# Last layer's routed sides of 24, 16 and 16 graphs, with the places of steps and tiles set anew

## Chip, cores and metric

The kernel runs on one core of one Trainium2 chip. The metric is device time in microseconds. It is one program with an instruction stream for each engine: TensorE (PE), VectorE (DVE), ScalarE (ACT), GpSimd (POOL) and SyncE (SP, which issues DMAs).

## The reference

64 graphs of 128 nodes with 128 features pass through four layers. Each layer adds a graph mixer and then a mixture of eight experts to the running sum, each of them fed with a layer norm:

```python
x = x + _L0_gnn_ref(_layernorm(x, axis=-1), adj, ...)   # dense attention with two small layers behind it
x = x + _L0_ffn_ref(_layernorm(x, axis=-1), ...)        # top 2 of 8 experts, gelu, hidden 512
x = x + _L1_gnn_ref(...)                                # masked attention
x = x + _L1_ffn_ref(...)                                # top 1 of 8 experts, with a capacity
x = x + _L2_gnn_ref(...)                                # additive attention
x = x + _L2_ffn_ref(...)                                # top 2 of 8 experts, relu, hidden 512
x = x + _L3_gnn_ref(...)                                # four edge scores, picked by adj
x = x + _L3_ffn_ref(...)                                # top 2 of 8 experts, gelu, hidden 256
```

## The kernel before

**Halves and mixes.** The graphs are worked on in halves of 8 graphs (1,024 tokens, two blocks of four graphs). A layer has 8 halves; half h = 8k + n is number n of layer k, so the last layer has halves 24 to 31. For each half a class (`Mix0` to `Mix3`) yields the steps of one engine. In the last layer these are, on PE, the transposes of the normed input, four score products (s0 to s3), the transposes of the softmax, the attention product, the transposes and gate products of the routing, and the ranks (`Mix3.pe`). VectorE has the residual (sum of the experts' rows), the norm, the kinds and picks of edges, the maxima of the softmax, a second norm (send), the choice of experts, and the rows' places (slots). Two halves are under way at any time, since each buffer is used by every second half.

**Routing.** When a half's slots are known, POOL scatters its normed rows to a DRAM buffer sorted by expert (`route_pool`, L488: 16 indirect DMAs for two choices). A set of halves routed together is a side. Once all halves of a side have scattered, its rows are read back in tiles of 128 rows, each of one expert (`Stream`, `Tiles`). A tile on PE is `up` (L974, products into hid) and `down` (L986, into xy); every fourth tile has row transposes first (L964). ACT makes the hidden values (L1055), VectorE copies the weights (L1100) and adds the bias to the results (L1107). SP loads rows (L1155) and stores results to expert_rows (L1161). In the next layer POOL gathers a half's rows by `gather_pool` (L506: 16 indirect DMAs) once the side that holds the half is stored whole. After the last layer the same is done by the class `Finish`: gathers, residual, store of the output; these are F0 to F6 below.

**Sides.** `SIDE` gives the side of each half, `None` for the last half of the last layer, which is not routed: it runs through all eight experts (`Dense`, L1016, L1029) and has its answer kept by the choices. A side of t tokens in a layer with c choices has t·c/128 + 7 tiles: in the last layer 39, 55 and 39.

**Order.** No engine picks its work at run time. `Woven.run` merges the generators of an engine by the number that each step yields, and the instructions are written in that order. A step of half h is placed at `h + x + PACE[k](x)` (`Half.at`, `PACE` interpolated over `KNOTS`); the tiles of a side lie evenly in a window of `WINDOWS`, counted in halves from the layer's start; `RELOAD` places the load of the next layer's expert weights on SP, `DENSE_WINDOWS` the unrouted half's products, and `FINISH` the gather (POOL) and the residual (VectorE) of each half after the last layer. ACT's store of that half's output lies 0.05 behind the residual:

```python
def at(self, x):
    return self.h + x + float(np.interp(x, KNOTS, PACE[self.k]))
...
def due(self, n):
    return self.start + 0.01 + (self.end - self.start - 0.04) * (n - self.t0) / self.n
```

So these numbers set orders alone, and semaphores set the times. POOL's steps are the gather of a half at x = -0.5 and its scatter at 2.82 (2.63 in layer 0). SP's loads of x stand at -1.7 and wait until the residual of the half two before has freed the buffer.

Of the kernel before, what the change touches and what calls it, by code (L numbers as in the profile page):

```python
# [43 lines left out]
TOPK = [2, 1, 2, 2]  # L44

SIDE = [[0, 0, 1, 1, 1, 2, 2, 2], [0, 0, 1, 1, 1, 2, 2, 2], [0, 0, 1, 1, 1, 2, 2, 2], [0, 0, 1, 1, 1, 2, 2, None]]
SIDES = [max(s for s in side if s is not None) + 1 for side in SIDE]
ROUTED = sum(s is not None for side in SIDE for s in side)
DENSE = [n for n in range(HALVES) if SIDE[-1][n] is None]  # L50
STREAM = np.cumsum([0] + SIDES).tolist()
FIRST = [[side.index(s) for s in range(n)] for n, side in zip(SIDES, SIDE)]
LAST = [[HALVES - 1 - side[::-1].index(s) for s in range(n)] for n, side in zip(SIDES, SIDE)]
# [51 lines left out]
class Half:  # L105
# [410 lines left out]
def block_rows(ap, block):  # L516
# [2 lines left out]

WINDOWS = [[(5.363, 7.097), (7.381, 9.191), (10.834, 12.101)],
           [(5.204, 7.161), (7.471, 9.064), (10.258, 12.231)],
           [(5.257, 7.728), (7.75, 9.952), (10.028, 12.683)],
           [(5.301, 7.028), (7.498, 9.573), (9.74, 11.967)]]
RELOAD = [12.718, 12.526, 12.835]

KNOTS = np.arange(-1.75, 3.51, 0.25)
PACE = [[-0.204, -0.376, -0.342, -0.482, -0.651, 0.037, -0.174, -0.003, -0.024, -0.238, 0.014, -0.026, -0.069, -0.038, 0.014, -0.027, -0.048, 0.168, 0.179, 0.422, 14.598, 16.47],
# [1639 lines left out]
```

How the kernel before makes its waits and increments, by code:

```python
    def wait(self, n):  # L167
        self.eng.wait_ge(self.sem, n)
# [22 lines left out]
def sends_landed(eng, S, T, u):  # L191
    if T.old:
        eng.wait_ge(S[f"sent{u}"], sent(T, T.n // 2))
# [6 lines left out]
def norm_dve(v, S, T, R, chain, start, end, x, eps, shifted, out, ready, B=None):  # L202
# [30 lines left out]
    yield from done(v.tensor_tensor(b["g"], b["y0"], b["y0"], ALU.mult))  # L233
    yield from done(v.scalar_tensor_tensor(b["r0"], b["g"], -NEWTON / P, b["ve"], ALU.mult, ALU.mult))
    yield from done(v.scalar_tensor_tensor(b["y1"], b["r0"], NEWTON_ONE, b["y0"], ALU.add, ALU.mult))
    yield from done(v.tensor_tensor(b["g"], b["y1"], b["y1"], ALU.mult))
    yield from done(v.scalar_tensor_tensor(b["r1"], b["g"], -0.5 / P, b["ve"], ALU.mult, ALU.mult))
    yield from done(v.scalar_tensor_tensor(b["rstd"], b["r1"], NEWTON_TWO, b["y1"], ALU.add, ALU.mult))
    v.scalar_tensor_tensor(b["shift"], b["sum"], -0.5, b["rstd"], ALU.mult, ALU.mult).then_inc(S[shifted], 1)
    yield T.at(start + step * time.up())
    if T.k in ALL_BY_ACT:
        return
    v.wait_ge(S[shifted], T.half)
    u = T.us[0]
    if ready == "send_ready":
        sends_landed(v, S, T, u)
# [11 lines left out]
def ln_apply_act(a, S, T, out, x, shifted, ready, B):  # L258
    a.wait_ge(S[shifted], T.half)
    for u in T.us if T.k in ALL_BY_ACT else T.us[-1:]:
        if ready == "send_ready":
            sends_landed(a, S, T, u)
# [22 lines left out]
def route_transpose_pe(pe, S, T, R):  # L286
    if T.h:
        pe.wait_ge(S["ranks_read"], min(T.half - 1, ROUTED))
    if T.h + 1 < LAYERS * HALVES and (T.h + 1) // HALVES == 3:
```

## Time and profile before

| | us |
|---|---|
| median of 3 runs | 1858.64 |
| lowest and highest of them | 1852.02, 1866.58 |
| the profiled execution | 1849.67 |
| its span, from the first to the last instruction | 1847.9 |
| PE busy in the span | 1568.4 |
| VectorE busy | 1279.2 |
| ScalarE busy | 1157.5 |
| POOL busy | 1080.3 |

### The profile page before, as it was taken

The numbers are of one execution on the slowest core, as the hardware profiler recorded it, in microseconds if no ns is written. First come the engines' busy times: TensorE is split into PE (matmuls) and PEld (weight loads), VectorE is DVE, ScalarE is ACT, GpSimd is POOL, SyncE is SP. The second block draws the span as 40 slices with busy tenths as digits, with TensorE's granted clock in tenths as the row PEclk, the third lists the DMA queues.
The fourth block names the chain that finished last, engine by engine and source line by source line (L and its number), as shares of the span: only waits on it lengthen the run. The fifth ranks groups of instructions, "written<-read, shape, count | busy, mean of one in ns | idle before, by whom it ended". The sixth has DMA issues, their size and how long they took to land.

```text
span 1847.9 us, 42805 instructions
## 1 busy us (share of the span) xinstructions
PE 1568.4 (85%) x12116; PEld 1439.9 (78%) x12140; DVE 1279.2 (69%) x5208; ACT 1157.5 (63%) x3470; POOL 1080.3 (58%) x1012
## 2 busy tenths in 40 slices
PE   3666699899979998999779789899989977868898
PEld 3455589898858997879669688899989977768876
DVE  5788877867584557776867768655857677866544
ACT  2455577766747765667557557677767756757552
POOL 3146643473678227765577688646367437776675
PEclk8677799999979998999979889999989989979999
DMA  5311231332234327342332643343343254344553
GB/s 150 113 45 64 75 120 59 105 115 78 81 118 123 100 69 228 116 135 60 106 96 94 208 128 101 102 132 104 96 139 111 79 167 142 118 137 127 166 164 98
DMA packets 248136, 211.06 MB, mean 114 GB/s; under 512 B 37585, under 2 KB 202082, under 8 KB 247906
## 3 DMA queue, kind: packets, MB, share of 16 engines
q1 hardware_dynamic: 208738, 130.67, 23.9%
q0 software_dynamic: 27648, 56.68, 10.1%
q10 hardware_dynamic: 11520, 20.98, 3.1%
q8 instruction: 104, 1.70, 0.4%
q14 instruction: 126, 1.03, 0.2%
HBM read 117.23 MB, written 90.96 MB: 113 GB/s over the span
## 4 chain that ended last, share of the span: by engine, by line
PE 59%; ACT 10%; DVE 10%; POOL 8%; issue 7%; DMA 3%; SPq 1%; ACTq 1%; DVEq 0%; POOLq 0%
PE hid L974 18%; PE xy L986 17%; PE ps L705 9%; POOL sb_yin L506 5%; ACT sb_x_hT L1055 3%; POOL routed_rows L488 3%; PE xy L964 2%; ACT sb_pr L734 2%; PE ps L681 2%; PE ps L690 2%; PE ps L303 2%; PE xy L1029 2%; PE hid L1016 2%; DVE sb_stats L222 1%; DVE sb_xw L614 1%
## 5 line engine op out<-in xcount | busy, mean ns | idle before, releaser
L1055 ACT ACTIVATE sb_x_hT<-hid,sb_wall 128x128 f32<-128x128 f32 x1798 | 522.8, 378 | 316.5 <-PE hid L974 311.7
L488 POOL DMA_INDIRECT routed_rows<-sb_send,sb_slot x432 | 445.9, 1032 | 320.2 <-DVE sb_slot L477 194.6
L506 POOL DMA_INDIRECT sb_yin<-expert_rows,sb_slot_y x432 | 426.6, 987 | 223.3 <-issue 128.0
L986 PE MATMUL xy<-sb_wall,sb_x_hT 128*128 x3596 | 504.4, 281 | 36.8 <-ACT sb_x_xT L1048 18.5
L974 PE MATMUL hid<-sb_x_xT,sb_x_w 128*128 128x128 f32 x3596 | 504.0, 281 | 20.7 <-DVE sb_x_w L1100 12.8
L986 PEld LDWEIGHTS xy<-sb_wall,sb_x_hT 128*128 128x128 f32 x3596 | 446.7, 193 | 56.0 <-issue 54.2
L974 PEld LDWEIGHTS hid<-sb_x_xT,sb_x_w 128*128 128x128 f32 x3596 | 457.7, 197 | 30.0 <-issue 18.0
L1100 DVE COPY sb_x_w<-sb_wall 128x512 f32 (+1 forms) x516 | 217.7, 427 | 295.3 <-PE hid L974 275.0
L1107 DVE TENSOR_TENSOR sb_x_y<-xy,sb_b 128x128 f32<-128x128 f32 x516 | 114.1, 281 | 72.5 <-PE xy L986 69.6
L681 PE MATMUL ps<-sb_const,sb_xn 128*128 128x128 f32 x384 | 62.9, 311 | 88.9 <-DVE sb_xn L249 78.7
L681 PEld LDWEIGHTS ps<-sb_const,sb_xn 128*128 128x128 f32 x384 | 49.9, 159 | 94.9 <-DVE sb_xn L249 62.0
L964 PE MATMUL xy<-sb_const,sb_x_row 128*128 128x128 f32 x516 | 85.9, 292 | 37.7 <-DMA sb_x_row<-routed_rows 37.7
L1048 ACT ACTIVATE sb_x_xT<-xy 128x512 f32<-128x512 f32 (+1 forms) x132 | 79.9, 606 | 59.8 <-PE xy L964 59.6
L715 ACT ACTIVATE sb_tT<-ps 128x512 f32<-128x512 f32 x160 | 90.5, 611 | 23.8 <-PE ps L681 16.5
L581 POOL TENSOR_SCALAR sb_mask<-sb_adj 128x512 bf16<-128x512 int32 x48 | 74.4, 1567 | 50.2 <-DMA sb_adj<-adj 49.8
L1242 POOL TENSOR_TENSOR sb_sc<-sb_sc,sb_lnf_w 128x512 f32<-128x512 f32 x16 | 20.5, 1294 | 137.5 <-DVE sb_sc L249 129.4
L964 PEld LDWEIGHTS xy<-sb_const,sb_x_row 128*128 128x128 f32 x516 | 66.4, 153 | 40.0 <-issue 38.0
L222 DVE BATCH_NORM_STATS2 sb_stats<-sb_xw 128x6 f32<-128x128 f32 x448 | 93.1, 275 | 0.1
L734 ACT ACTIVATE sb_pr<-sb_sc,sb_softmax 128x128 f32<-128x128 f32 x192 | 74.4, 405 | 5.9 <-DVE sb_softmax L726 5.8
L672 PE MATMUL ps<-sb_const,sb_pr 128*128 128x128 f32 x256 | 49.6, 331 | 31.6 <-ACT sb_pr L734 31.2
L303 PEld LDWEIGHTS ps<-sb_gate,sb_tT 128*128 128x128 f32 x512 | 66.2, 209 | 5.9 <-ACT sb_tT L344 5.8
L303 PE MATMUL ps<-sb_gate,sb_tT 128*128 128x8 f32 x512 | 66.6, 266 | 3.8 <-ACT sb_tT L344 3.8
(263 smaller groups left out, 2637.9 us busy)
## 6 DMA issues: line engine op xcount, KB each, us to landing
sb_x_row<-routed_rows SPq DMA_DIRECT2D x516, 64.0 KB
expert_rows<-sb_x_y SPq DMA_DIRECT2D x120, 256.0 KB
sb_adj<-adj SPq DMA_DIRECT2D x64, 256.0 KB, 3.4
residual<-sb_xw ACTq DMA_DIRECT2D x64, 256.0 KB, 2.2
sb_xin<-residual SPq DMA_DIRECT2D x62, 256.0 KB, 2.7
sb_wall<-F_w SPq DMA_DIRECT2D x48, 256.0 KB
routed_rows<-sb_pad SPq DMA_DIRECT2D x120, 64.0 KB, 1.6
routed_rows<-sb_send,sb_slot POOLq DMA_INDIRECT x432
```

The source lines that it names most:

```text
L222: last = v.bn_stats(st[:, j, :], tile)
L303: last = pe.matmul(R.ps[u][:, g * E:(g + 1) * E], R.tT[u][:, g * P:(g + 1) * P], R.wg[T.k], start=True, stop=True)
L488: g.indirect_dma_start(R.xbuf[T.side], bass.IndirectOffsetOnAxis(ap=R.slot[:, c, n:n + 1], axis=0), R.send[u][:, j, :], None).then_inc(S[f ...
L506: g.indirect_dma_start(y[:, j, c, :], None, R.ybuf[k % 2][side][0:TILES[k][side] * P, :], bass.IndirectOffsetOnAxis(ap=R.slot_y[:, c, n:n ...
L681: last = pe.transpose(R.ps[u][:, g * P:(g + 1) * P], src[u][:, g * P:(g + 1) * P], R.ident)
L705: last = pe.matmul(ps[:, c], lhs[u][:, c], b, start=(row is None and (hide is None or g == 0)), stop=(hide is None and (row is None or g = ...
L964: last = pe.transpose(X.xy[(q + 1) % 2][:, i * P:(i + 1) * P], X.row[q % 4][:, i, :], R.ident)
L974: last = pe.matmul(X.hid[n % 2][:, cs], X.w[n % 3][:, cs], X.xT[q % 2][:, t:t + P], start=True, stop=True)
L986: last = pe.matmul(y, X.hT[n % 2][:, c * P:(c + 1) * P], R.wall[:, bass.ds(e * Y.WB + (Y.H + c * P), P)], start=(c == 0), stop=(c == Y.NC ...
L1055: last = a.activation(X.hT[n % 2][:, cs], X.hid[n % 2][:, cs], func, bias=R.wall[:, bass.ds(e * Y.WB + (Y.WC + c), 1)])
L1100: v.tensor_copy(X.w[n % 3][:, 0:Y.H], R.wall[:, bass.ds(e * Y.WB, Y.H)]).then_inc(S["w"], Y.up(n))
L1107: last = v.tensor_tensor(X.y[q % 2][:, i, :], X.xy[q % 2][:, i * P:(i + 1) * P], R.b2[:, bass.ds(e[(QUAD * q + i) % IDS] * P, P)], ALU.add)
```

## The change

It changes constants only. In the last layer halves 0 to 2 form side 0 (24 graphs, 55 tiles), halves 3 and 4 side 1 and halves 5 and 6 side 2 (16 graphs, 39 tiles each); half 7 is unrouted as before. All windows, the three reload places, all paces and the finishing places are new numbers.

```diff
-SIDE = [[0, 0, 1, 1, 1, 2, 2, 2], [0, 0, 1, 1, 1, 2, 2, 2], [0, 0, 1, 1, 1, 2, 2, 2], [0, 0, 1, 1, 1, 2, 2, None]]
+SIDE = [[0, 0, 1, 1, 1, 2, 2, 2], [0, 0, 1, 1, 1, 2, 2, 2], [0, 0, 1, 1, 1, 2, 2, 2], [0, 0, 0, 1, 1, 2, 2, None]]
...
-WINDOWS = [[(5.363, 7.097), (7.381, 9.191), (10.834, 12.101)],
-           [(5.204, 7.161), (7.471, 9.064), (10.258, 12.231)],
-           [(5.257, 7.728), (7.75, 9.952), (10.028, 12.683)],
-           [(5.301, 7.028), (7.498, 9.573), (9.74, 11.967)]]
-RELOAD = [12.718, 12.526, 12.835]
+WINDOWS = [[(5.561, 7.066), (7.254, 8.963), (10.63, 11.988)],
+           [(5.613, 7.57), (7.76, 8.656), (10.268, 12.136)],
+           [(5.097, 7.746), (7.784, 9.921), (10.115, 12.656)],
+           [(6.261, 6.937), (8.08, 9.535), (10.754, 12.132)]]
+RELOAD = [12.588, 12.886, 13.364]
...
-DENSE_WINDOWS = [(36.388, 38.16)]
-FINISH = [(31.395, 33.053), (32.823, 34.187), (34.487, 35.005), (37.411, 36.578), (38.292, 37.19), (39.751, 37.326), (41.739, 43.881), (48.238, 38.379)]
+DENSE_WINDOWS = [(36.681, 37.68)]
+FINISH = [(31.689, 33.076), (32.236, 33.558), (34.941, 35.306), (36.054, 36.713), (36.306, 37.047), (38.745, 42.185), (42.129, 43.059), (50.292, 42.097)]
```

`PACE`, four rows of 22 numbers, is replaced as a whole; most of the new entries lie within 0.3 of the old ones. The last layer's row from x = -0.5 to 1.0 reads 0.597, 0.402, 0.221, 0.229, 0.411, 0.178, 0.115 before and 0.305, 0.462, 0.241, 0.362, 0.402, 0.191, 0.171 after.

## Rows read from the trace of the kernel before

**Rows 1.** The page: busy us, share of the span, instructions of each engine.
```profile
span 1847.9 us, 42805 instructions
...
PE 1568.4 (85%) x12116; PEld 1439.9 (78%) x12140; DVE 1279.2 (69%) x5208; ACT 1157.5 (63%) x3470; POOL 1080.3 (58%) x1012
```

**Rows 2.** Busy time by stretch: from:to, length, busy us (instructions), granted clock, DMA.
```profile
core 0: us, PE busy (x) PEld busy (x) DVE busy (x) ACT busy (x) POOL busy (x), PEclk, DMA share, GB/s
686.30:724.50 38.20, 29.64 (x171) 24.46 (x171) 28.66 (x126) 22.18 (x64) 24.13 (x25) 0.78 0.83 250
1522.50:1567.70 45.20, 34.16 (x275) 31.64 (x273) 35.55 (x144) 29.22 (x78) 34.52 (x36) 0.95 0.47 143
1600.90:1632.70 31.80, 18.85 (x120) 17.63 (x120) 25.59 (x102) 14.44 (x37) 24.63 (x24) 0.73 0.34 107
1732.80:1781.60 48.80, 45.71 (x343) 41.71 (x344) 23.26 (x80) 28.84 (x86) 37.21 (x39) 0.94 0.60 174
```

**Rows 3.** POOL's timeline, first DMA of six batches: start, us, instruction, idle ahead.
```profile
1500.88 1.00 POOL L506 DMA_INDIRECT sb_yin<-expert_rows,sb_slot_y  x1 [34.64 <-DMA expert_rows<-sb_x_y]
...
1604.97 1.01 POOL L488 DMA_INDIRECT routed_rows<-sb_send,sb_slot  x1 [0.30 <-issue]
...
1627.05 0.98 POOL L506 DMA_INDIRECT sb_yin<-expert_rows,sb_slot_y  x1 [0.30 <-issue]
...
1650.31 1.01 POOL L488 DMA_INDIRECT routed_rows<-sb_send,sb_slot  x1 [2.96 <-DVE sb_slot L477]
...
1700.13 1.00 POOL L488 DMA_INDIRECT routed_rows<-sb_send,sb_slot  x1 [8.88 <-DVE sb_slot L477]
...
1730.98 0.98 POOL L506 DMA_INDIRECT sb_yin<-expert_rows,sb_slot_y  x1 [9.18 <-DMA expert_rows<-sb_x_y]
```

**Rows 4.** PE's timeline in the last layer.
```profile
1522.19 1.06 PE L964 MATMUL xy<-sb_const,sb_x_row 128*128 128x128 f32 x4
...
1619.90 3.20 PE L705 MATMUL ps<-sb_xn,sb_tT 128*128 128x128 f32 x16
1632.73 0.66 PE L964 MATMUL xy<-sb_const,sb_x_row 128*128 128x128 f32 x2 [9.63 <-DMA sb_x_row<-routed_rows]
...
1677.74 1.50 PE L705 MATMUL ps<-sb_xn,sb_tT 128*128 128x128 f32 x12
...
1732.84 0.45 PE L964 MATMUL xy<-sb_const,sb_x_row 128*128 128x128 f32 x1 [2.53 <-DMA sb_x_row<-routed_rows]
```

**Rows 5.** The chain that ended last, its end.
```profile
1837.70 3.59 PE xy L1029 x32
1841.29 0.02 issue
...
1842.44 2.40 DVE sb_xw L609 x4
```

**Rows 6.** VectorE's timeline: maxima of halves 28 and 29, residual of half 29 between.
```profile
1513.04 1.26 DVE L724 TENSOR_REDUCE sb_softmax<-sb_sc 128x4 f32<-128x512 f32 x2
...
1522.48 0.61 DVE L614 SCALAR_TENSOR_TENSOR sb_xw<-sb_yin,sb_wts,sb_xin 128x128 f32<-128x128 f32 x2 [5.47 <-DMA sb_yin<-expert_rows,sb_slot_y]
...
1566.35 1.27 DVE L724 TENSOR_REDUCE sb_softmax<-sb_sc 128x4 f32<-128x512 f32 x2
```

**Rows 7.** Busy time of tile sb_x_w (PE, PEld, VectorE), then of tile sb_x_y.
```profile
1522.50:1567.70 45.20, 13.31 (x80) 11.37 (x80) 6.67 (x21) 0.95 0.47 143
...
1522.50:1567.70 45.20, 0.00 (x0) 0.00 (x0) 3.50 (x16) 0.95 0.47 143
```

**Rows 8.** SP's timeline and PE's, at the start of layer 2's side 0.
```profile
1069.44 0.93 SPq L548 DMA_DIRECT2D sb_xin<-residual  x2
...
1075.00 0.45 PE L964 MATMUL xy<-sb_const,sb_x_row 128*128 128x128 f32 x1 [4.88 <-DMA sb_x_row<-routed_rows]
```

**Rows 9.** Busy time of tile sb_x_xT (PE, PEld, ACT): last layer's sides 1 and 2.
```profile
1634.60:1725.20 90.60, 36.16 (x219) 30.97 (x220) 7.75 (x13) 0.93 0.47 142
1734.70:1781.50 46.80, 24.64 (x156) 21.35 (x156) 5.26 (x9) 0.96 0.60 174
```

**Rows 10.** PE's timeline at the start of layer 1's side 0.
```profile
724.51 0.76 PE L974 MATMUL hid<-sb_x_xT,sb_x_w 128*128 128x128 f32 x2 [5.36 <-DVE sb_x_w L1100]
```

**Rows 11.** Waits of the whole span: us in total, times, longest.
```profile
PE xy L964 <- DMA sb_x_row<-routed_rows: 37.7, 8, 9.6
```

More of the change, by code:

```diff
@@ L518, in block_rows @@
     return ap[block:block + 1, :, :].rearrange("b p c -> p (b c)")
-WINDOWS = [[(5.363, 7.097), (7.381, 9.191), (10.834, 12.101)],
-           [(5.204, 7.161), (7.471, 9.064), (10.258, 12.231)],
-           [(5.257, 7.728), (7.75, 9.952), (10.028, 12.683)],
-           [(5.301, 7.028), (7.498, 9.573), (9.74, 11.967)]]
-RELOAD = [12.718, 12.526, 12.835]
-KNOTS = np.arange(-1.75, 3.51, 0.25)
-PACE = [[-0.204, -0.376, -0.342, -0.482, -0.651, 0.037, -0.174, -0.003, -0.024, -0.238, 0.014, -0.026, -0.069, -0.038, 0.014, -0.027, -0.048, 0.168, 0.179, 0.422, 14.598, 16.47],
[3 rows of a table removed]
-DENSE_WINDOWS = [(36.388, 38.16)]
-FINISH = [(31.395, 33.053), (32.823, 34.187), (34.487, 35.005), (37.411, 36.578), (38.292, 37.19), (39.751, 37.326), (41.739, 43.881), (48.238, 38.379)]
+WINDOWS = [[(5.561, 7.066), (7.254, 8.963), (10.63, 11.988)],
[3 more added lines that the diff above has]
+RELOAD = [12.588, 12.886, 13.364]
+KNOTS = np.arange(-1.75, 3.51, 0.25)
+PACE = [[0.107, -0.063, -0.111, -0.331, -0.232, -0.111, -0.323, -0.036, 0.088, -0.091, -0.086, -0.035, 0.105, 0.03, -0.061, -0.02, 0.203, 0.053, 0.053, 0.153, 10.849, 15.887],
[3 rows of a table added]
+DENSE_WINDOWS = [(36.681, 37.68)]
+FINISH = [(31.689, 33.076), (32.236, 33.558), (34.941, 35.306), (36.054, 36.713), (36.306, 37.047), (38.745, 42.185), (42.129, 43.059), (50.292, 42.097)]
 def load_x(s, S, T, R):
```

6 rows, old and new, of the table PACE are left out of this document.

## Prediction

> **What bounds the kernel now.** I read the page's busy shares first: TensorE is busy for 85% of the span, no other engine for more than 69% [rows 1]. An average hides the stages, so the busy time by stretch came next. Three kinds of stretch are to be seen in it [rows 2]. Where tiles and mix steps lie woven, and where side 2 of the last layer runs alone (1732.8 to 1781.6), TensorE is busy for over nine tenths: there it is the bound. Where only mix steps are left (686.3 to 724.5, 1600.9 to 1632.7), it waits for chains through VectorE and ScalarE, at a granted clock of 0.78 and 0.73. The third kind shows only in POOL's own timeline [rows 3]. From 1500.9 us POOL issues gathers and scatters of the last layer in a row, sixteen indirect DMAs each. From the start of half 28's scatter (1604.97) to that of half 30's (1700.13) lie four batches (scatter 28, gather F0, scatter 29, gather F1) and two waits of 2.96 and 8.88 us for VectorE's slots. Without the waits that is 1700.13 - 1604.97 - 11.84 = 83.3 us, 20.8 for a batch. At such a pace POOL decides when rows are in DRAM: TensorE's row transposes of side 1 waited 9.63 us for them, those of side 2 another 2.53 [rows 4]. From side 2's first transposes (1732.84) TensorE works nearly without a gap to the end of the unrouted half (1841.29); one residual follows [rows 5].
>
> So the last layer has two clocks: POOL's queue up to half 30's scatter, and TensorE after it. What the change does to the time is read from the first.
>
> **The change, part by part.** The tiles of the last layer stay 133 (39 + 55 + 39 become 55 + 39 + 39) and no step is added or removed. Only orders differ, so I worked out each queue's order from the steps' places.
>
> *POOL.* In the last layer and after it, the order is the same batch by batch: scatter 28, F0, scatter 29, F1, scatter 30, F2 to F6. Its one change is in layer 0, where the gathers of halves 8 and 9 go ahead of a multiply and an add. I cost that at nothing: POOL is 58% busy over the span [rows 1].
>
> *Side 0's place.* Before, its 39 tiles began after half 28's last attention step, with the row transposes at 1522.19 [rows 4]. Now the 55 tiles need half 26 too and stand after half 29's last attention step. Half 29's residual began at 1522.48, when its gather landed, and its row maxima ended 45.2 us later (1566.35 + 1.27) [rows 6]. In that stretch VectorE was busy for 35.55 us, of which 6.67 were weight copies and 3.50 results of tiles that now come later [rows 2, 7]: 25.4 us of mix work remain. The stretch can take 25.4 us (no wait left) to 45.2 us (nothing saved). In the tile-free 686.3 to 724.5 the span was 38.2/28.66 = 1.33 times VectorE's work [rows 2]; by that ratio I take 33 us. From the end of half 28's maxima (1513.04 + 1.26) to the transposes were 7.9 us [rows 4, 6]. So side 0 starts at 1522.5 + 33 + 7.9 = 1563.4.
>
> *Layer 2.* SP's first row load for side 0 of layer 2 stood behind a load of x that was let go at 1069.44, and TensorE waited 4.88 us for the rows [rows 8]. In the new order the row load stands ahead of that load, and VectorE's first weight copies ahead of half 21's residual. TensorE is the bound for the rest of that layer, so I carry the 4.9 us forward: side 0 of the last layer starts at 1558.5. Bounds: nothing, if the weights are late too; 4.9.
>
> *Side 0's length.* Between its first and last tile now stand only two short steps on TensorE (half 28's ranks after tile 19, half 30's transposes after tile 42). Side 2 alone took 46.8 us for the 38 steps from its first tile to its last, 1.23 each; side 1, with two halves' mix woven in, 90.6/54 = 1.68 [rows 9]. Nearer the first: 55 x 1.23 = 67.7 us. TensorE's own busy time gives 45.71/39 = 1.17 as the lower end [rows 2]. VectorE is the cover that could fail: at 0.54 us a tile (6.67/21 + 3.50/16) it has 30 us for tiles and some two thirds of a half's mix, about 20 us by the 25.4 above; that is below 67.7. Were it not, each microsecond over would count in full.
>
> *What is late next.* VectorE's last routing step of half 28 stood behind all 39 tiles of side 0 and stands now behind all 55. Transposes to first tile took 1.9 us (1632.73 to 1634.6) [rows 4, 9], so the slots are ready at 1558.5 + 1.9 + 67.7 = 1628.1. POOL would have begun that scatter at 1604.97: it stands idle for 23.1 us. Behind it in the same queue wait F0, scatter 29, F1, scatter 30. The two later waits (11.84 us) are for routing that does not get later by as much, so they are used up, and half 30's scatter starts 23.1 - 11.8 = 11.3 us later. Side 2's tiles wait for its rows, and the tail goes with them: **+11.3 us**. Side 1 doesn't matter to this: after side 0 come a little over one half's mix without tiles (38 us, as 686.3 to 724.5 held), 39 x 1.23 = 48 us of tiles and some 8 us of mix steps, so it ends near 1722, and TensorE then waits for rows until 1744.
>
> *The end.* Half 29's residual (F5) now stands behind the whole unrouted half on VectorE, beside F6's, whose chain took 2.40 us [rows 5]: **+2.4**. F2's wait of 9.18 us [rows 3] falls away, because half 26 is now on side 0; but POOL's last five gathers end before TensorE does, so this gives nothing.
>
> *Layers 0 and 1.* Layer 0's side 0 starts behind half 3's ranks instead of ahead, and its side 1 four steps earlier; layer 1's side 0 starts behind half 13's transposes and three products. Before, that side's first tile (724.51) waited 5.36 us for VectorE [rows 10]. It will start some 11 us later, but the mix runs ahead meanwhile. In that layer tiles hide in the mix chain, so I take 0, with bounds -8 and +11.
>
> *SP, reload.* The last layer's weights are requested behind half 31's load of x, that is after 1522.5; side 0 needs them at 1558. If that cover were gone, each late microsecond would count in full.
>
> Sum: +11.3 + 2.4 = +13.7 us; layer 2's gain is in it. The profiled execution, 1849.67 us, becomes 1863; it lay 9 us below the median of the three runs. On the median, 1858.64, the change gives **1872**.
>
> **Rivals.**
> *Hidden.* If the stretch takes 25.4 us and a tile 1.17, the slots come at 1617.3 and the delay is 12.3 - 11.8 = 0.5 us. Then 1859 to 1861. For it: VectorE's work in the stretch is small. Against it: 1.33 in the other stretches. It decides below 1617.
>
> *Clock.* Twelve matmuls of one kind took 1.50 us at full clock, sixteen 3.20 in the tile-free 1619.90 [rows 4]: 0.125 against 0.20 each. If the chain's products before side 0 (five steps, about 7 us at full clock) run at the lower level throughout, side 0 starts up to 7 us later, and POOL passes it on: 1879. For it: granted 0.73 to 0.78 where no tiles are woven in. Against it: part of this is in the 33 us already. The Trainium skill ("TensorE: Matmul & The Clock Gate", Part 1: The HAM clock gate) says that the array is throttled unless work releases it, which speaks against drawing all tiles out of a stretch. By that rule the upper figure holds; the trace agrees that such stretches are granted less.
>
> *Row waits vanish (faster).* Over the whole span TensorE waited 37.7 us in eight places for routed rows [rows 11]. Four sides now start later than their scatters. If that takes two thirds of it and no scatter is late, the time is 1858.64 - 25 = 1834. For it: 9.63 us before side 1 surely goes. Against it: POOL is behind that wait, and a later tile does not speed POOL. It decides if half 28's scatter starts before 1605.
>
> **How the numbers follow.** The sum's case has 0.48, with a range of its own of 1864 to 1880 (4 us either way for the stretch, half way from 33 to 25.4, and 4 for layers 0 and 1). Hidden 0.20, clock 0.20, row waits 0.12. Between 1.23 and 1.68 us a tile lie 25 us, of which I leave half in the range: 1849 to 1892. About 1% can be told from no change. Faster by more than that (under 1840): 0.11, nearly all of the row waits. Slower (over 1877): a quarter of the sum's case and most of the clock's, 0.31. Between: 0.58.
>
> **What would show it.** Half 28's scatter starting near 1628 after a POOL wait of 15 to 30 us for VectorE's slots; no waits ahead of scatters 29 and 30; TensorE's first row transposes of side 2 near 1744, after 10 to 20 us of waiting; the wait of 9.63 gone; two residuals after the last matmul. It is wrong if POOL shows no such gap, if side 2 starts before 1735, or if the layers ahead are off by more than 8 us at the last layer's start.

## The result, and the profile after

The changed kernel takes 1844.37 us (median of 7 runs, 1840.51 to 1848.56), the kernel before in the same series 1859.33 (7 runs). The ratio is 0.9937, 95% interval 0.9915 to 0.9960: a gain of 7 to 16 us, 11.7 in the middle. The forecast was 1872 with a range of 1849 to 1892, and the time lies 5 us below that range.

The profiled execution of the kernel before lay 9.7 us below its median, that of the changed one (1844.37 us, span 1842.6) on its median. So the two traces differ by 5.3 us only, less than the medians; about half of the measured gain is not in them. Where a difference of two traces carries an argument below, other kernels with the same order are named beside it.

The page after, to be held against [rows 1]: span, then busy us, share and instructions of each engine.
```profile
span 1842.6 us, 42808 instructions
...
PE 1563.2 (85%) x12116; PEld 1433.5 (78%) x12140; DVE 1273.7 (69%) x5208; ACT 1156.7 (63%) x3470; POOL 1082.5 (59%) x1012
```
The shares hardly differ. The stages do: busy time by stretch, columns as in [rows 2], first of the kernel before, then of the changed one. Both are cut at the first tile of layer 1's side 0, of layer 2's sides 0 and 2, at layer 2's last tile, and at the first tile of the last layer's side 2.
```profile
0.00:724.50 724.50, 587.37 (x4324) 528.00 (x4338) 503.67 (x2184) 444.19 (x1279) 353.81 (x329) 0.89 0.34 102
724.50:1076.90 352.40, 298.84 (x2307) 275.93 (x2315) 262.32 (x998) 217.56 (x694) 239.35 (x212) 0.90 0.38 116
1076.90:1346.50 269.60, 246.72 (x2133) 237.59 (x2136) 184.99 (x728) 184.27 (x599) 170.11 (x159) 0.98 0.37 111
1346.50:1493.10 146.60, 141.28 (x1238) 139.23 (x1239) 105.18 (x420) 107.01 (x351) 78.08 (x75) 0.98 0.36 108
1493.10:1734.70 241.60, 191.72 (x1452) 176.53 (x1450) 171.42 (x717) 153.69 (x430) 164.11 (x163) 0.89 0.47 141
1734.70:1847.90 113.20, 102.51 (x667) 82.65 (x667) 51.61 (x163) 50.76 (x119) 74.81 (x77) 0.97 0.47 143
```
```profile
0.00:739.10 739.10, 589.62 (x4368) 526.07 (x4381) 509.47 (x2237) 449.71 (x1292) 370.55 (x341) 0.89 0.34 103
739.10:1061.50 322.40, 286.25 (x2264) 266.35 (x2272) 245.26 (x925) 210.06 (x675) 220.01 (x195) 0.93 0.40 119
1061.50:1330.00 268.50, 247.55 (x2141) 237.35 (x2144) 188.82 (x752) 185.05 (x607) 173.97 (x164) 1.00 0.39 116
1330.00:1470.30 140.30, 138.60 (x1230) 137.64 (x1231) 98.60 (x386) 106.58 (x352) 75.66 (x75) 0.98 0.39 113
1470.30:1728.40 258.10, 198.13 (x1452) 182.51 (x1450) 181.77 (x751) 154.36 (x427) 178.00 (x174) 0.85 0.46 137
1728.40:1842.60 114.20, 103.04 (x667) 83.60 (x667) 49.75 (x159) 50.95 (x119) 64.28 (x67) 0.95 0.45 130
```
Up to layer 2's last tile the change is 22.8 us ahead (1493.1 - 1470.3). Most of it is made by the start of layer 2: layer 1's side 0 begins 14.6 us later, and layer 2's side 0 all the same 15.4 us sooner (1061.5 for 1076.9). From layer 2's last tile to the first tile of the last layer's side 2 the change then loses 16.5 us (258.1 for 241.6), and about 1 us more behind it. TensorE's matmul records are as many in both (10,000 up to layer 2's last tile, 1,452 in the next stretch). Ahead, the gain is 12.2 us of busy time (sum of the first four rows, 1274.2 to 1262.0) and 10.6 us of idle time. In the last layer the loss is 6.4 us of busy time, at a granted clock of 0.85 for 0.89, and 10.1 us of idle time.

The waits for routed rows over the span, answering [rows 11]:
```profile
PE xy L964 <- DMA sb_x_row<-routed_rows: 13.5, 6, 4.5
```
They fell by 24.2 us, 16.4 of it ahead of the last layer (25.5 us in six places there, 9.1 in five now). TensorE's idle time there fell by 10.6 us only, so its other waits grew by 5.8 us.

POOL in the last layer, answering [rows 3]: first gather of half 29's rows, then the scatters of halves 28, 29 and 30.
```profile
1477.02 1.12 POOL L506 DMA_INDIRECT sb_yin<-expert_rows,sb_slot_y  x1 [35.72 <-DMA expert_rows<-sb_x_y]
1590.15 1.00 POOL L488 DMA_INDIRECT routed_rows<-sb_send,sb_slot  x1 [6.59 <-DVE sb_slot L477]
1638.78 1.00 POOL L488 DMA_INDIRECT routed_rows<-sb_send,sb_slot  x1 [1.69 <-DVE sb_slot L477]
1690.64 1.01 POOL L488 DMA_INDIRECT routed_rows<-sb_send,sb_slot  x1 [10.69 <-DVE sb_slot L477]
```
TensorE's first row transposes of the three sides, answering [rows 4]:
```profile
1539.07 1.05 PE L964 MATMUL xy<-sb_const,sb_x_row 128*128 128x128 f32 x4
1653.29 0.60 PE L964 MATMUL xy<-sb_const,sb_x_row 128*128 128x128 f32 x4
1726.50 1.09 PE L964 MATMUL xy<-sb_const,sb_x_row 128*128 128x128 f32 x4 [4.46 <-DMA sb_x_row<-routed_rows]
```
VectorE's last results of the unrouted half and the two residuals behind them, answering [rows 5]:
```profile
1833.92 1.12 DVE L1143 SCALAR_TENSOR_TENSOR sb_q<-xy,sb_r,sb_q 128x128 f32<-128x128 f32 x4 [0.66 <-PE xy L1029]
1834.96 1.28 DVE L609 TENSOR_TENSOR sb_xw<-sb_xin,sb_yin 128x512 f32<-128x512 f32 x2
...
1837.48 1.29 DVE L609 TENSOR_TENSOR sb_xw<-sb_xin,sb_yin 128x512 f32<-128x512 f32 x2
```
The wait of 9.63 us ahead of side 1 is gone and two residuals follow the last matmul, as said. But half 28's scatter starts at 1590, not 1628; POOL's waits ahead of the scatters have not gone; side 2's row transposes start at 1726.5, not near 1744; and the layers ahead come 22.8 us early, where 4.9 were said and 8 allowed. By the prediction's own marks it is wrong.

### The profile page after: what moved, and what is told of

Read it like the earlier page. It is cut to its first block, busy times and chain, and to the rows that moved or that the text cites. A ratio compares the mean times of both kernels' runs of the same rounds, so it can differ in the third digit from the quotient of the medians.

```text
span 1842.6 us, 42808 instructions
## 1 busy us (share of the span) xinstructions
PE 1563.2 (85%) x12116; PEld 1433.5 (78%) x12140; DVE 1273.7 (69%) x5208; ACT 1156.7 (63%) x3470; POOL 1082.5 (59%) x1012
## 4 chain that ended last, share of the span: by engine, by line
PE 54%; DVE 13%; ACT 11%; POOL 10%; issue 8%; DMA 3%; SPq 1%; ACTq 1%; DVEq 0%; POOLq 0%; another core or an unknown queue 0%
PE hid L974 16%; PE xy L986 16%; PE ps L705 9%; POOL routed_rows L488 5%; ACT sb_x_hT L1055 4%; POOL sb_yin L506 4%; DVE sb_stats L222 2%; PE xy L964 2%; PE ps L690 2%; ACT sb_pr L734 2%; PE ps L681 2%; PE xy L1029 2%; PE hid L1016 2%; PE ps L303 1%; ACT sb_x_xT L1048 1%
## 5 line engine op out<-in xcount | busy, mean ns | idle before, releaser
L506 POOL DMA_INDIRECT sb_yin<-expert_rows,sb_slot_y x432 | 431.1, 998 | 211.7 <-issue 127.3
L986 PE MATMUL xy<-sb_wall,sb_x_hT 128*128 x3596 | 503.2, 280 | 36.2 <-ACT sb_x_hT L1055 18.2
L974 PE MATMUL hid<-sb_x_xT,sb_x_w 128*128 128x128 f32 x3596 | 499.9, 280 | 17.8 <-DVE sb_x_w L1100 9.7
L974 PEld LDWEIGHTS hid<-sb_x_xT,sb_x_w 128*128 128x128 f32 x3596 | 452.6, 195 | 27.9 <-ACT sb_x_xT L1048 14.6
L964 PEld LDWEIGHTS xy<-sb_const,sb_x_row 128*128 128x128 f32 x516 | 64.0, 148 | 16.4 <-issue 16.2
L672 PE MATMUL ps<-sb_const,sb_pr 128*128 128x128 f32 x256 | 47.6, 324 | 22.6 <-ACT sb_pr L734 22.5
```

Of the source, the lines that this page charges most:

```text
L506: g.indirect_dma_start(y[:, j, c, :], None, R.ybuf[k % 2][side][0:TILES[k][side] * P, :], bass.IndirectOffsetOnAxis(ap=R.slot_y[:, c, n:n ...
L964: last = pe.transpose(X.xy[(q + 1) % 2][:, i * P:(i + 1) * P], X.row[q % 4][:, i, :], R.ident)
L974: last = pe.matmul(X.hid[n % 2][:, cs], X.w[n % 3][:, cs], X.xT[q % 2][:, t:t + P], start=True, stop=True)
L986: last = pe.matmul(y, X.hT[n % 2][:, c * P:(c + 1) * P], R.wall[:, bass.ds(e * Y.WB + (Y.H + c * P), P)], start=(c == 0), stop=(c == Y.NC ...
```

## Experiments

The ratio of each kernel goes against runs of the kernel before on the same chip (medians 1855.0 to 1855.6; 1859.33 for the change). Microseconds behind a ratio are its distance from 1 times 1855. Where two kernels are compared by their ratios, the difference is uncertain by some 5 us.

| kernel | median us | ratio, 95% interval | us |
|---|---|---|---|
| the change | 1844.37 | 0.9937, 0.9915 to 0.9960 | -11.7 |
| last layer's part only | 1872.64 | 1.0098, 1.0078 to 1.0118 | +18.2 |
| layers 0 to 2 only | 1849.09 | 0.9974, 0.9956 to 0.9993 | -4.8 |
| layers 0 and 1 only | 1875.53 | 1.0122, 1.0099 to 1.0145 | +22.6 |
| layer 2 only | 1861.97 | 1.0038, 1.0022 to 1.0053 | +7.0 |
| layers 0 to 2, halves 24 to 27 | 1865.11 | 1.0044, 1.0025 to 1.0063 | +8.2 |
| layers 0 to 2, halves 24 to 28 | 1879.93 | 1.0108, 1.0084 to 1.0132 | +20.0 |
| last layer from half 28 on | 1866.83 | 1.0050, 1.0031 to 1.0068 | +9.3 |
| layers 0, 1, halves 16 to 19 | 1854.57 | 0.9985, 0.9970 to 0.9999 | -2.8 |
| split undone | 1843.08 | 0.9932, 0.9915 to 0.9949 | -12.6 |
| last layer's side 0 woven | 1853.01 | 0.9988, 0.9977 to 0.9998 | -2.2 |
| layer 1's side 1 spread | 1863.66 | 1.0045, 1.0026 to 1.0065 | +8.3 |
| layer 2's side 0 late | 1873.90 | 1.0096, 1.0075 to 1.0116 | +17.8 |
| last layer's loads of the change | 1848.42 | 0.9957, 0.9941 to 0.9973 | -8.0 |
| last layer's steps of the change | 1898.97 | 1.0222, 1.0200 to 1.0243 | +41.2 |
| layer 2's rows late on SyncE | 1854.14 | 0.9999, 0.9986 to 1.0013 | -0.2 |
| layer 2's weight copies late | 1848.52 | 0.9973, 0.9955 to 0.9990 | -5.0 |
| last layer's side 1 later | 1850.18 | 0.9971, 0.9954 to 0.9988 | -5.4 |
| side 1 still later | 1851.99 | 0.9983, 0.9968 to 0.9998 | -3.2 |

### The change in parts, by layers

**Last layer's part only**, on the kernel before:

```diff
-SIDE = [[0, 0, 1, 1, 1, 2, 2, 2], [0, 0, 1, 1, 1, 2, 2, 2], [0, 0, 1, 1, 1, 2, 2, 2], [0, 0, 1, 1, 1, 2, 2, None]]
+SIDE = [[0, 0, 1, 1, 1, 2, 2, 2], [0, 0, 1, 1, 1, 2, 2, 2], [0, 0, 1, 1, 1, 2, 2, 2], [0, 0, 0, 1, 1, 2, 2, None]]
...
-           [(5.301, 7.028), (7.498, 9.573), (9.74, 11.967)]]
-RELOAD = [12.718, 12.526, 12.835]
+           [(6.261, 6.937), (8.08, 9.535), (10.754, 12.132)]]
+RELOAD = [12.718, 12.526, 13.364]
```
with the last row of `PACE`, `DENSE_WINDOWS` and `FINISH` of the change.

> Only the last layer's part of the change (its sides, its places, the reload ahead of it, the unrouted half and the finish); layers 0 to 2 as before. Theory A (the layers ahead gain about 24 us, seen as the last layer's first gather at 1477.0 in place of 1500.9, and the last layer gives some 15 to 19 us of it back): slower than before, by 12 to 19 us, 1871 to 1878. Rival B (the new split itself gains): faster by 8 to 15 us, 1844 to 1851. Rival C (neither part has an effect of its own, the profile of before being a quick execution): within 4 us of before.

Theory A's figure came true: 18.2 us slower. In the trace layer 2's last tile comes at 1499.7 (before 1493.1), side 0's first at 1572.0 (1527.5), side 2's first at 1759.7 (1734.7).

**Layers 0 to 2 only:** rows 0 to 2 of `WINDOWS` and `PACE` and the first two of `RELOAD` from the change.

```diff
-WINDOWS = [[(5.363, 7.097), (7.381, 9.191), (10.834, 12.101)],
+WINDOWS = [[(5.561, 7.066), (7.254, 8.963), (10.63, 11.988)],
...
-RELOAD = [12.718, 12.526, 12.835]
+RELOAD = [12.588, 12.886, 12.835]
```

> Only the places of layers 0 to 2 and the two reloads among them; the last layer as before. Theory A: faster by 18 to 28 us, 1831 to 1841, quicker than the whole change, since the last layer of before passes an early start on. Rival B: within 4 us of before. Rival D (the last layer's POOL queue swallows an early start: its waits for slots grow by what came earlier): faster by 5 to 12 us only, with POOL's waits in the last layer longer than 55 us in all.

A miss for A: 4.8 us, not 18 to 28. D's figure is near, but not its reason: POOL's waits for slots in the last layer are 11.8 us as before. Layer 2's side 0 starts at 1060.7, as in the change (1061.5). But layer 2's last tile comes at 1486.0 instead of 1470.3: its side 2 takes 152.3 us for 140.3. Most of the gain was there and went among these tiles.

**Layers 0 and 1 only**, and **layer 2 only:** row 0 and 1 of both tables with the first reload, and row 2 with the second.

```diff
-RELOAD = [12.718, 12.526, 12.835]
+RELOAD = [12.588, 12.526, 12.835]
```
```diff
-RELOAD = [12.718, 12.526, 12.835]
+RELOAD = [12.718, 12.886, 12.835]
```

> Only the places of layers 0 and 1 and the reload between them. Theory A with the gain spread as in the trace (15.4 us ahead at layer 2's first tile, 4.9 of it the wait for rows that layer 2's own order takes away): faster by 8 to 14 us, 1845 to 1851. If all the gain were layer 2's: within 4 us of before.

> Only the places of layer 2 and the reload ahead of it. Theory A: the row waits of 4.9 and 7.8 us shrink, side 2 packs tighter: faster by 6 to 13 us, 1846 to 1853. The prediction's own step (the wait of 4.9 us only): faster by 5. If all the gain were made in layers 0 and 1: within 4 us of before.

Both are slower, by 22.6 and 7.0 us, where gains had been expected, while the two together gain 4.8: the prices of the parts don't add up. The first loss of the former is a single wait, TensorE's idle time ahead of a tile of layer 1's side 1:
```profile
844.27 2.08 PE L974 MATMUL hid<-sb_x_xT,sb_x_w 128*128 128x128 f32 x8 [4.76 <-DVE sb_x_w L1100]
```
VectorE's weight copy (843.68) stands behind the clipping of half 16's gathered rows, a step of layer 2 at its old place, and that waits for POOL:
```profile
840.63 3.16 DVE L1549 COPY_PREDICATED sb_yin<-sb_yin,sb_clip 128x512 f32<-128x512 uint8 x5 [1.78 <-POOL sb_yin L1535]
843.68 0.53 DVE L1100 COPY sb_x_w<-sb_wall 128x512 f32 x1
```
 
So A fell as a sum of layers, and the next runs test theory E: the parts meet where the first halves of one layer run among the last tiles of the layer ahead.

### The seam moved

`pace_of(self.k, self.n)` takes the place of `PACE[self.k]` in `Half.at`, so that the first halves of a layer can have another row. The first two kernels are layers 0 to 2 only with `EARLY` the change's last row, for n < 4 and n < 5:

```diff
-        return self.h + x + float(np.interp(x, KNOTS, PACE[self.k]))
+        return self.h + x + float(np.interp(x, KNOTS, pace_of(self.k, self.n)))
...
+def pace_of(k, n):
+    return EARLY[k] if k in EARLY and n < 4 else PACE[k]
```

> Layers 0 to 2 of the change, the last layer's sides, tiles and finish of before, and of the last layer's steps those of halves 24 to 27 at the change's places, those of 28 to 31 at the places of before. Theory E (the parts were not additive because the last layer's first halves run among the tiles of layer 2's side 2, and their places fit only the layer 2 they were set with): side 2 of layer 2 ends 14 to 23 us ahead of before instead of 7, and the last layer of before passes that on: 1833 to 1843. Rival F (what the layers ahead gain is lost in the last layer whatever the places at the seam, or the loss sits in layer 2's own tiles): 1846 to 1852, as with layers 0 to 2 alone.

> As the kernel with halves 24 to 27, with half 28 at the change's places as well (its gather and residual also run among the tiles of layer 2's side 2). Theory E: 1831 to 1843, within 5 us of the other. Rival F: 1846 to 1852. If half 28 at those places sets the last layer's side 0 back, as in the whole change: 5 to 15 us above the kernel with halves 24 to 27.

Both missed, and the first shows how. From layer 2's first tile on TensorE runs level with the change (within 0.9 us) to 1458 us, so that halves 24 to 27 had carried the gain that far. Then comes one wait, for a weight copy that stands on VectorE behind half 28's residual, and that waits 8.69 us for its gathered rows (lines of this kernel are 7 higher; TensorE first, then VectorE):
```profile
1468.89 2.07 PE L981 MATMUL hid<-sb_x_xT,sb_x_w 128*128 128x128 f32 x8 [7.07 <-DVE sb_x_w L1107]
...
1465.01 1.14 DVE L621 SCALAR_TENSOR_TENSOR sb_xw<-sb_yin,sb_wts,sb_xin 128x128 f32<-128x128 f32 x4 [8.69 <-DMA sb_yin<-expert_rows,sb_slot_y]
1468.42 0.42 DVE L1107 COPY sb_x_w<-sb_wall 128x512 f32 x1
```
Half 27's slots come at 1551.5; they come at 1514.2 in the change and at 1530.6 where all halves of the last layer have its places and the sides of before (split undone, below). So the loss has gone to where the two lists of places now meet, between halves 27 and 28. With half 28 moved as well, layer 2's last tile is nearly as early as in the change (1475.2), but the last layer's side 1 begins at 1664.1, with halves 24 to 27 at 1645.2 and before the change at 1634.6. The loss is larger, and lies in the last layer; the wait that makes it was not looked up.

**Last layer from half 28 on** is the last layer's part with halves 24 to 27 at the places of before (`EARLY` the row of before, n < 4). **Layers 0, 1, halves 16 to 19** is layers 0 and 1 with layer 2's row of the change for n < 4.

> Layers 0 to 2 of before; the last layer's new sides, tiles, reload and finish, but halves 24 to 27 at the places of before, so that only what follows layer 2's side 2 is new. Theory E: the 5 to 7 us that the last layer's part alone lost among layer 2's tiles are gone, the rest stays: 9 to 14 us over before, 1865 to 1870. Rival F: 15 to 19 us over, 1871 to 1875.

> Places of layers 0 and 1 of the change, and of layer 2's steps those of halves 16 to 19; the tiles of layer 2 and its halves 20 to 23 as before. Theory E: the 20 us that layers 0 and 1 alone lost were lost at the seam (the first 6 us at one wait of TensorE for weight copies behind half 16's residual on VectorE), so layer 1's side 2 starts near 942 instead of 956 and the whole is 0 to 14 us faster than before, 1842 to 1856. Rival F: slower than before by 14 to 20 us still.

E holds in both. In the first, layer 2's last tile is back at 1493.0, and 9.3 us are lost instead of 18.2. In the second, layer 1's side 2 starts at 944.2 (before 945.4; without the four halves 956.5), and the 22.6 us are gone; but layer 2's side 0, at its old place, starts at 1076.7, so nothing is gained either.

### One order of the change undone

**Split undone:** the whole change with `SIDE`, the last layer's windows, the third reload, `DENSE_WINDOWS` and `FINISH` of before.

```diff
-SIDE = [[0, 0, 1, 1, 1, 2, 2, 2], [0, 0, 1, 1, 1, 2, 2, 2], [0, 0, 1, 1, 1, 2, 2, 2], [0, 0, 0, 1, 1, 2, 2, None]]
+SIDE = [[0, 0, 1, 1, 1, 2, 2, 2], [0, 0, 1, 1, 1, 2, 2, 2], [0, 0, 1, 1, 1, 2, 2, 2], [0, 0, 1, 1, 1, 2, 2, None]]
...
-           [(6.261, 6.937), (8.08, 9.535), (10.754, 12.132)]]
+           [(5.301, 7.028), (7.498, 9.573), (9.74, 11.967)]]
```

> The whole change with the split alone undone: the last layer's sides of 16, 24 and 16 graphs with the tile stretches, the reload, the unrouted half and the finish of before, while all steps of all layers stand at the change's places. Theory S (the layers ahead gain, the new split costs some 12 us, and the two are separate): 1828 to 1838, the quickest so far. Rival P (the steps' places and the tile stretches fit only each other): 1846 or more; side 0 or side 1 of the last layer then waits where the whole change does not.

The time lies between both ranges: 12.6 us faster, the same as the change. S is right that nothing hangs on the split in layers 0 to 2 and wrong that it costs 12 us. Its stretches, cut as above from layer 2's side 2 on:
```profile
1331.40:1471.00 139.60, 137.94 (x1230) 136.76 (x1231) 101.72 (x411) 106.30 (x351) 80.20 (x75) 0.99 0.40 117
1471.00:1732.00 261.00, 201.51 (x1451) 185.03 (x1450) 172.19 (x722) 155.02 (x430) 168.92 (x163) 0.85 0.43 129
```
The last layer takes 261.0 us with the old sides and 258.1 with the new, at the same granted clock of 0.85. What makes it longer than 241.6 are the places of its steps, not the new sides: with the places of before behind the same layers 0 to 2 it takes 243.9 (layers 0 to 2 only), with the new places behind the old layers 260.0 (last layer's part only).

**Side 0 woven:** the last layer's side 0 from the place 6.06 to 7.2 and the third reload at 12.85.

```diff
-           [(6.261, 6.937), (8.08, 9.535), (10.754, 12.132)]]
-RELOAD = [12.588, 12.886, 13.364]
+           [(6.06, 7.2), (8.08, 9.535), (10.754, 12.132)]]
+RELOAD = [12.588, 12.886, 12.85]
```

> The whole change with the last layer's weights reloaded right behind layer 2's last tile and side 0's 55 tiles begun four attention steps earlier and ended among half 30's attention steps. Theory G (the last layer's loss is the 115 us of stretches without tiles, at a granted clock of 0.71 and 0.73): side 0's first tile near 1530 instead of 1541, the whole 4 to 10 us quicker than the change, 1834 to 1840. Rival H (half 30's chain of steps is what side 2 waits for, and tiles in it only lengthen it): 2 to 10 us slower than the change, 1846 to 1854, with half 30's slots later than 1690.

H's figures hold. Side 0 starts at 1528.0 as G said, but its last tile comes at 1624.3 instead of 1610.0 and half 30's slots at 1693.5 instead of 1690.4. H's reason, that side 2 waits for half 30, falls with the last two runs below.

**Layer 1's side 1 spread**, and **layer 2's side 0 late:**

```diff
-           [(5.613, 7.57), (7.76, 8.656), (10.268, 12.136)],
+           [(5.613, 7.57), (7.6, 9.064), (10.268, 12.136)],
```
```diff
-           [(5.097, 7.746), (7.784, 9.921), (10.115, 12.656)],
+           [(5.3, 7.746), (7.784, 9.921), (10.115, 12.656)],
```

> The whole change, but layer 1's side 1 begins ahead of half 15's products and ends behind half 16's attention, as before the change. If packing these tiles between half 15's and half 16's products is what gains in layer 1 (its last tile came 7.6 us earlier, the row wait ahead of side 2 fell from 9.0 to 2.5): 5 to 9 us slower than the change, 1849 to 1854. If tiles merely hide in the mix chain there, as the prediction had it: within 3 us of the change, 1841 to 1848.

> The whole change, but layer 2's side 0 begins later by a fifth of a half, so that its first row loads stand behind half 23's load of x on SyncE and its first weight copies behind half 21's residual on VectorE, as before the change. The prediction's step (4.9 us are gained there): 1849, in the range 1847 to 1852. If the whole 16 us at that place come from this order: 1856 to 1862. If it is hidden: within 3 us of the change.

Each takes away more than the whole gain: 20.0 and 29.5 us against the change (8.3 + 11.7, 17.8 + 11.7). Both lie beyond all that was expected. In the former the wait for rows ahead of layer 1's side 2 is back, with 10.38 us, and layer 2's side 0 starts at 1077.3, as before the change:
```profile
955.57 1.09 PE L964 MATMUL xy<-sb_const,sb_x_row 128*128 128x128 f32 x4 [10.38 <-DMA sb_x_row<-routed_rows]
```
These 15.8 us are carried to the end, and some more with them (side 2 of the last layer begins 21.6 us later than in the change); nothing behind absorbs them.

**Rows late on SyncE**, and **weight copies late on VectorE**, each alone (`run_sync`, `run_dve` of `Tiles`):

```diff
-            yield Y.start - 0.1
+            yield Y.start + (0.12 if (Y.k, Y.side) == (2, 0) else -0.1)
```
```diff
-            yield Y.start
+            yield Y.start + (0.13 if (Y.k, Y.side) == (2, 0) else 0)
```

> The whole change, with nothing moved but SyncE's first row loads of layer 2's side 0: behind half 22's adjacency and half 23's load of x again, as before; TensorE and VectorE keep the change's order. If this order alone makes the 29 us that a later start of this side cost: 1865 to 1875. The prediction's price: 4.9 us, 1847 to 1852. If the 29 us came from the places of the tiles among the steps: within 7 us of the change, 1841 to 1851.

> The whole change, with nothing moved but VectorE's first weight copies of layer 2's side 0: behind half 21's residual and its first norm steps again, as before. The prediction had these copies as the condition of its 4.9 us: if TensorE's first tile waits for them, it starts some 5 to 8 us later and the whole is 1849 to 1854; if the rows are what it waits for in any case: within 3 us of the change.

The first row of TensorE is from the kernel with late rows, the second from that with late weight copies:
```profile
1068.97 1.09 PE L964 MATMUL xy<-sb_const,sb_x_row 128*128 128x128 f32 x4 [9.76 <-DMA sb_x_row<-routed_rows]
```
```profile
1065.27 2.04 PE L974 MATMUL hid<-sb_x_xT,sb_x_w 128*128 128x128 f32 x8 [5.49 <-DVE sb_x_w L1100]
```
SyncE's order alone is worth 11.5 us (the ratios' distance, 0.0062), the copies 6.7, each give or take 5. The 11.5 lie between the ranges that were expected. In the change the first row load is issued at 1052.0, with late rows at 1064.3, behind the load of x that is let go at 1062.7. That costs side 0 a start at 1070.8 instead of 1061.5, and 15.5 us at layer 2's last tile (1485.8); with late copies side 0 starts at 1065.3. The two orders make 18.2 of the 29.5 us; the rest, from moving this side's tiles as well, was not taken apart.

### The last layer's places

Both kernels have layers 0 to 2 of the change and the sides, windows and finish of before; the last row of `PACE` is one of the change up to x = 0 and of before behind it, or the other way round.

```diff
-        [-0.042, -0.205, -0.339, 0.743, 0.78, 0.597, 0.402, 0.221, 0.229, 0.411, 0.178, 0.115, 0.152, 0.07, 0.161, 0.122, 0.248, 0.03, 0.235, 0.435, 10.829, 18.151]]
+        [-0.176, -0.2, -0.12, 0.097, -0.051, 0.305, 0.462, 0.241, 0.229, 0.411, 0.178, 0.115, 0.152, 0.07, 0.161, 0.122, 0.248, 0.03, 0.235, 0.435, 10.829, 18.151]]
```

> Layers 0 to 2 of the change and the last layer's sides, tile stretches and finish of before; of the last layer's steps, those ahead of a half's own start (loads of x and adjacency, gathers) at the change's places, those behind it (residual, norms, attention, routing) at the places of before. Theory J (layer 2's last tiles are quicker in the change since the next layer's adjacency and gathers are asked for earlier on SyncE and POOL): layer 2's last tile near 1471, and the last layer of before behind it, 1829 to 1838. Rival K (the places of the steps on TensorE, VectorE and ScalarE do it): layer 2's last tile near 1486 and the whole as with layers 0 to 2 alone, 1845 to 1852.

> The converse: loads, adjacency and gathers of the last layer at the places of before, residual, norms, attention and routing at those of the change; sides, tile stretches and finish of before. Theory J: layer 2's last tile near 1486 and the last layer as slow as with all steps at the change's places, 1854 to 1862. Rival K: as with the split alone undone, 1840 to 1847.

K holds in the first kernel (1848.4), and neither theory in the second (1899.0). Layer 2's last tile comes at 1487.9 and 1488.0, as late as with none of these places (1486.0); with all of them it comes at 1471.0. It takes loads and steps together, and the second mixture is the slowest kernel of all.

### What the last layer's side 2 waits for

The last layer's side 1 in the whole change, later in two steps, and half 29's residual ahead of the unrouted half's end. The first kernel's edit is shown; in the second side 1 has (8.45, 9.85):

```diff
-           [(6.261, 6.937), (8.08, 9.535), (10.754, 12.132)]]
+           [(6.261, 6.937), (8.28, 9.7), (10.754, 12.132)]]
...
-FINISH = [(31.689, 33.076), (32.236, 33.558), (34.941, 35.306), (36.054, 36.713), (36.306, 37.047), (38.745, 42.185), (42.129, 43.059), (50.292, 42.097)]
+FINISH = [(31.689, 33.076), (32.236, 33.558), (34.941, 35.306), (36.054, 36.713), (36.306, 37.047), (38.745, 37.4), (42.129, 43.059), (50.292, 42.097)]
```

> The whole change with two places set anew: the last layer's side 1 begins a fifth of a half later (half 30's routing on VectorE then stands behind tile 11 of it instead of 16), and half 29's residual stands among the unrouted half's units on VectorE instead of behind them. Theory M (half 30's slots, ready at 1690 behind side 1's tiles, decide when side 2's rows come; side 1 itself has 11 us to spare at its end): scatter of half 30 at 1682 to 1686 instead of 1690.6, side 2's first tile 4 to 7 us earlier, one residual after the last matmul instead of two, 1836 to 1841. Rival N (side 1's end takes over as what side 2 waits for, or the steps ahead of it set the slots): within 3 us of the change, 1841 to 1847.

> The same with side 1 still later by 0.17 of a half. Theory M: half 30's scatter right behind the gather ahead of it (1680), the gain no larger since side 1's last tile now comes after side 2's rows: 1836 to 1843. Rival N: 1845 to 1852, side 1's end being late.

M fell, and the times lie above N's range in the first kernel (1850.2) and in it in the second. Half 30's scatter starts at 1687.5 and 1684.1 instead of 1690.6, and yet side 2's first tile comes at 1733.8 and 1738.4 instead of 1728.4. The residual that was moved did what it should: from the last matmul's end to the span's end are 6.6 us instead of 8.7. SyncE's timeline shows what side 2 waits for; first the changed kernel, then that with side 1 later:
```profile
1713.82 6.28 SPq L1161 DMA_DIRECT2D expert_rows<-sb_x_y  x3
1720.83 3.23 SPq L1155 DMA_DIRECT2D sb_x_row<-routed_rows  x5
```
```profile
1711.50 15.60 SPq L1161 DMA_DIRECT2D expert_rows<-sb_x_y  x4
1727.98 1.93 SPq L1155 DMA_DIRECT2D sb_x_row<-routed_rows  x4
```
Side 2's row loads (L1155) stand on SyncE behind side 1's last stores (L1161): their place is the start of side 2's window less 0.1 (10.654), that of the last store the end of side 1's plus 0.01 (9.545). These stores wait for side 1's last tile (1717.0 and 1724.0). The scatter's last DMA had started at 1710.4 and 1708.0. In the kernel before it is the same: last tile at 1725.2, then
```profile
1722.61 5.75 SPq L1161 DMA_DIRECT2D expert_rows<-sb_x_y  x3
1729.10 2.78 SPq L1155 DMA_DIRECT2D sb_x_row<-routed_rows  x5
```
From side 1's last tile to side 2's first are 9.3 to 11.5 us in every kernel traced here (9.5 before, 11.4 in the change), and the first row load is issued 1.1 to 1.2 us behind the last store in each. From the start of the scatter's last DMA to side 2's first tile the time varies from 13.8 to 34.6 us. So side 1's end and SyncE's order decide, not POOL. Row loads ahead of these stores were not tried.

## Why the prediction was wrong

**Layers 0 and 1 (0, bounds -8 and +11): this step failed.** Its fact was right: layer 1's side 0 starts 14.6 us later (about 11 were said). Its conclusion, that tiles hide in the mix chain, was not. Layer 1's side 1 took 65.4 us from first to last tile instead of 87.7, with fewer other steps among its tiles; the row wait ahead of side 2 shrank from 9.0 to 2.5 us; and layer 2's side 0 began 15.4 us sooner. Side 1's stretch (columns as in [rows 2]) and the row waits from 830 to 960 us, each before and after:
```profile
810.10:897.80 87.70, 83.38 (x685) 78.30 (x688) 64.65 (x211) 60.28 (x197) 53.77 (x46) 0.98 0.29 90
824.80:890.20 65.40, 64.82 (x571) 63.52 (x572) 44.38 (x141) 45.55 (x157) 42.53 (x37) 1.00 0.34 100
```
```profile
PE xy L964 <- DMA sb_x_row<-routed_rows: 9.0, 1, 9.0
PE xy L964 <- DMA sb_x_row<-routed_rows: 2.5, 1, 2.5
```
That layer 2's early start is no chance of one execution is seen from the other kernels: it lies at 1060.1 to 1063.9 in nine others with all places of layers 0 to 2, 1074.5 to 1077.7 in those with the places of before. Spreading side 1 again cost 20.0 us. The 15.4 us are not this step's alone, though: with layer 2's rows late again and all else as changed, the side starts at 1070.8, so that 9.3 of them go. Each of the two orders is needed, and they have no separate prices.

**Layer 2 (-4.9): right in kind, too small.** Rows and weight copies were what counted, but the price was read from the wait that the old order left, 4.88 us [rows 8]. In the new order the same queueing on SyncE makes a wait of 9.76 and costs 11.5 us. The wait in the old order was what was left over beside all that was late already; it did not bound what the order is worth. The gain at side 2's tiles (140.3 for 146.6 us) was not foreseen at all; it needs the last layer's places too. With all three layers counted, 22.8 us were gained ahead of the last one, where the sum had 4.9.

**POOL as the last layer's clock: wrong.** POOL's order stayed the same, as worked out, and F2's wait of 9.18 went and gave nothing. But [rows 3] only show that POOL had much to do, and the row wait of 2.53 [rows 4] that rows came last; what held their loads back was not looked up. It was SyncE's queue, with side 1's last store ahead of them. So side 1, which was said not to matter, sets the start of side 2: it ended at 1717.0, near the 1722 that were said, and TensorE then waited 4.46 us for rows and not until 1744.

**Half 28's slots behind all 55 tiles: a misreading of the code.** `route_rows_dve` divides its stretch in five, but for two choices in the last layer only two of its waits run, so the slots are written two fifths in: behind tile 37 of 55, and behind tile 35 of 39 before. VectorE's timeline has them among side 0's weight copies, 20 us ahead of that side's last tile (1610.0):
```profile
1589.63 0.16 DVE L476 CAST sb_slot<-sb_r 128x8 int32<-128x8 f32 x1
1589.71 0.16 DVE L477 CAST sb_slot<-sb_r 128x8 int32<-128x8 f32 x1
1589.87 0.29 DVE L1100 COPY sb_x_w<-sb_wall 128x256 f32 x1
```
With the right place the sum itself would have had 1560.4 + 37 x 1.23 = 1605.9, 0.9 us behind 1604.97, which the later waits of 11.84 us take up, and +11.3 would have been nothing.

**Side 0's place and length: right.** From half 29's residual (1500.79) to the transposes (1539.07) are 38.3 us; 33 + 7.9 = 40.9 were said (25.4 x 1.33 is 33.8). From first to last tile are 69.1 us; 67.7 were said. VectorE's cover held, and so did SyncE's reload: it was asked for from 1509 us on, and no weights were waited for at 1540.9.

**What bounds the kernel: in part misread.** That TensorE is busy for over nine tenths where tiles and steps lie woven holds for layer 2 from its side 0 on (246.72 of 269.60 us, 141.28 of 146.60). The one woven stretch that [rows 2] shows, 1522.5 to 1567.7, has 34.16 of 45.20, which is 76%.

**The end (+2.4): right.** From the last matmul's end to the span's end are 8.7 us (1833.9 to 1842.6), before 6.6 (1841.3 to 1847.9).

**The last layer's loss was nearly the forecast's, by another way.** Without layer 2's 4.9, the sum had 18.6 us for it; 16.5 + 1.0 are seen in the trace, 18.2 with the last layer's part alone. The agreement is chance. No delay was handed on by POOL; side 1 ended later behind layer 2's last tile (247 us for 232), and this with the old sides as well (251, split undone). Of the 16.5 us, 6.4 are longer busy time at a lower granted clock, 10.1 are idle time; which of the layer's steps makes them was not settled.

**The rivals.** *Hidden* said rightly that the slots would not be late, though for another reason, and its time was still off by the layers ahead. *Clock* put side 0 up to 7 us later; it began 2.6 us sooner after the residual than in the sum, although the tile-free stretch ahead of it was granted 0.71 (columns as in [rows 2]):
```profile
1470.00:1541.00 71.00, 44.11 (x276) 40.38 (x275) 53.68 (x213) 36.73 (x97) 49.63 (x48) 0.71 0.49 144
```
The Trainium skill ("TensorE: Matmul & The Clock Gate", Part 1: The HAM clock gate) has the array throttled unless work releases it; by the 0.71 the trace agrees. The stretch came out without an addition for it all the same. *Row waits vanish* was the nearest, 10 us too low: 24.2 of 37.7 us went, its two thirds, and half 28's scatter started at 1590, before its 1605. It had a chance of 0.12 only. What it lacked is the last layer's loss of 17.5 us; and 5.8 us of what it named came back as other waits, while 12.2 us of busy time, which it did not name, were gained.

## What to carry to other kernels

Where one list of places orders all engines, a part's price taken alone can mislead: here the last layer's places alone cost 18 us, those of layers 0 and 1 alone 23, those of layer 2 alone 7, and all together gained 12. A forecast for such a change should have a range on the good side as wide as the waits at the starts of all stretches (37.7 us here), and at each start the instruction that issues the load has to be found in its own queue, with what stands ahead of it there. A wait read from the old order is no upper bound: the same queueing showed as 4.9 us there and cost 11.5 in the new order.

## What was not expected of the hardware

From layer 2's last tile to the last layer's side 2 as many matmul records (1,452) took 198.13 us of TensorE's busy time instead of 191.72, at a mean granted clock of 0.85 for 0.89. Ahead of that, 10,000 records took 12.2 us less, at a higher granted clock in two of the four stretches (0.93 for 0.90 from layer 1's to layer 2's side 0, 1.00 for 0.98 up to side 2) and at the same in the other two. How much of the 12.2 us is the clock's is not shown, since each stretch there holds other records than before. But about half of the gain ahead and two fifths of the last layer's loss were time in which TensorE was busy, not idle time, and a sum of waits would have missed both.
